# Attention and expert kernel: wider GpSimd sums, high parts from ScalarE, halved group sums, f32 rows for the first image

### Which function is being tuned?

```python
def reference(x, ...):            # x: (16, 128, 32, 32) f32, 1024 pixels an image
    # 1. attention over the pixels of an image, 4 heads of 32 channels
    xn = (x - run_mean) * rsqrt(run_var + 1e-5) * gamma + beta
    q, k, v = split(einsum('oc,bchw->bohw', qkv_w, xn) + qkv_b)
    attn = softmax(einsum('bnchw,bncyx->bnhwyx', q, k) / sqrt(128))
    x = x + out_w @ einsum('bnhwyx,bncyx->bnchw', attn, v) + out_b
    # 2. tokens (16, 1024, 128), linear attention in 8 heads of 16 channels
    t = tokens(x); y = layer_norm(t)
    k, v = head_norm(y) * w_k + b_k, head_norm(y) * w_v + b_v
    t = t + y + y @ (k.T @ v / N)                  # per head
    # 3. 8 experts of 128 -> 256 -> 128, each token in its best two
    y = layer_norm(t)
    p = softmax(y @ gate_w + gate_b); top two kept, the other weights are 0
    t = t + y + sum_e p[e] * (gelu(y @ W1[e] + b1[e]) @ W2[e] + b2[e])
    return t as (16, 128, 32, 32)
```

### Which lines change?

- GpSimd's sums of two key blocks are made of four operations of 512 columns (before: eight of 256), and GpSimd waits for the end of each of them, of each low part and of each normalisation before it goes on.
- The high parts of q and k are written by ScalarE from PSUM, ahead of the f32 copy; GpSimd makes only the low parts. For image 0 VectorE made two of the four pairs of parts; now GpSimd makes all low ones.
- The group sums, d, u and the squares' sums are made in two halves of four blocks.
- ScalarE, not VectorE, copies the gram matrix and what is derived from it. The head mask is multiplied into the value rows once at the start.
- The prefix counts over eight blocks are three doubling additions (before: eight in a chain); the slots of both choices are made in one operation.
- The row maxima of the first half of image 0 are taken from f32 products of the unsplit q and k, four heads at a time.
- For the last image two of the four sums are left out; TensorE adds those blocks itself.
- All places are chosen anew, with a second table for the iterations that prepare no further image.

```diff
-    AT = {'q0': 2, 'k0': 3, 'q1': 4, 'k1': 7, 'rank': 1, 't2_0': 8, 't2_1': 10, 'proj0': 11, 'proj1': 12, 'mrow1': 13, 'v0': 14, 'v1': 15, 'z2T0': 17, 'z2T1': 18, 'logits': 19, 'zT0': 23, 'zT1': 27, 'mrow0': 29, 'gram': 28, 'usum': 30, 'xn': 1, 'values1': 0, 'values0': 17, 'x_bias': 27, 'ln1': 10, 'z2': (12, 14, 15, 17), 'gexp': 20, 'ln0': 16, 'z': (19, 19, 20, 20), 'square': 22, 'ln_heads': 26, 'split': (2, 3, 5, 6), 'norm1': 6, 'norm0': 30, 'd16': 20, 'u': 23, 'scatter': (9, 11, 12, 14, 17, 17, 20, 24), 'max1': 12, 'max0': 28, 'kv1': 2, 'kv2': 4, 'kv3': 4, 'slot_numbers': 2, 'stats1a': 8, 'stats1b': 10, 'deviations1': 11, 'gate': (20, 23, 23, 23, 24, 24, 24, 24, 25, 25, 26, 26, 26, 26, 27, 29), 'prefix': (27, 27, 27, 27, 28, 28, 30, 31), 'stats0a': 11, 'stats0b': 12, 'deviations0': 17, 'gsum': 20, 'ss': 25, 'heads': 26, 'turn': 1, 'den_sum': 2, 'sum': (5, 9, 13, 19), 'den1': 5, 'den0': 21}
+    AT = {'q0': 2, 'k0': 3, 'q1': 4, 'k1': 7, 'rank': 1, 't2_0': 8, 't2_1': 10, 'proj0': 11, 'proj1': 12, 'mrow1': 14, 'v0': 13, 'v1': 16, 'z2T0': 17, 'z2T1': 18, 'logits': 20, 'zT0': 23, 'zT1': 27, 'mrow0': 29, 'gram': 28, 'usum': 30, 'xn': 0, 'values1': 0, 'values0': 17, 'x_bias': 27, 'ln1': 11, 'z2': (12, 14, 14, 15), 'gexp': 21, 'ln0': 16, 'z': (18, 18, 20, 21), 'square': 21, 'ln_heads': 26, 'split': (2, 3, 5, 6), 'norm1': 5, 'norm0': 29, 'd16': (20, 20), 'u': (22, 23), 'scatter': (8, 10, 11, 13, 16, 17, 22, 24), 'max1': 12, 'max0': 28, 'kv1': 2, 'kv2': 4, 'kv3': 5, 'slot_numbers': 4, 'stats1a': 8, 'stats1b': 10, 'deviations1': 11, 'gate': (20, 21, 23, 23, 24, 25, 25, 25, 26, 26, 26, 27, 27, 27, 27, 27), 'prefix': (27, 28, 30), 'stats0a': 11, 'stats0b': 12, 'deviations0': 17, 'gsum': (19, 20), 'ss': (22, 24), 'heads': 26, 'turn': 1, 'den_sum': 2, 'sum': (5, 9, 13, 19), 'den1': 5, 'den0': 21}
 
     LAG = {
         "den1": -1, "q0": 1, "k0": 1, "q1": 1, "k1": 1, "rank": -3, "t2_0": -2, "den0": 0, "t2_1": -2,
         "proj0": -1, "proj1": -1, "mrow1": 0, "v0": 1, "v1": 1, "z2T0": -2, "z2T1": -2, "logits": -2,
         "zT0": -1, "zT1": -1, "mrow0": 1, "gram": -1, "usum": -1,
     }
-    SHARED = {n: (AT[n], LAG[n]) for n in LAG}
-    PAIRS, SUM_PARTS = 4, 8
+    AFTER = dict(AT)
+    AFTER.update({'rank': 0, 't2_0': 9, 't2_1': 10, 'proj0': 11, 'proj1': 13, 'z2T0': 17, 'z2T1': 18, 'logits': 20, 'zT0': 23, 'zT1': 25, 'gram': 29, 'usum': 31, 'values1': 4, 'ln1': 11, 'z2': (12, 13, 14, 14), 'gexp': 21, 'ln0': 15, 'z': (18, 18, 20, 21), 'square': 21, 'ln_heads': 25, 'norm1': 5, 'd16': (21, 21), 'u': (22, 23), 'scatter': (8, 10, 11, 13, 16, 17, 22, 24), 'kv1': 2, 'kv2': 4, 'kv3': 5, 'slot_numbers': 3, 'stats1a': 9, 'stats1b': 10, 'deviations1': 11, 'gate': (20, 20, 21, 23, 23, 24, 25, 25, 25, 26, 26, 27, 27, 27, 27, 28), 'prefix': (27, 29, 30), 'stats0a': 11, 'stats0b': 12, 'deviations0': 19, 'gsum': (19, 20), 'ss': (22, 24), 'heads': 26, 'den1': 5})
+    PAIRS, SUM_PARTS = 4, 4
     SUMMED = (0, 1, 2, 3)
-    ORDER = sorted(SHARED, key=lambda n: SHARED[n][0])
-
-    OTHER_WEIGHTS_AT = max(AT[n] for n in ("q0", "k0", "q1", "k1")) + 1
+    LAST_SUMMED = (0, 1)
+
+    def summed_at(n):
+
+        return LAST_SUMMED if n == 2 * B - 1 else SUMMED
+
+    def table(pair, p):
+
+        return AT if 2 * pair + p < B else AFTER
+
+    def order(pair, p):
+
+        return sorted(LAG, key=lambda n: table(pair, p)[n])
...
+    FIRST_ROWS = tuple((12 + 2 * u, u) for u in range(8))
 
     def startup_rows(b, half):
 
         return b == 0 and half == 0
+
+    def row_banks(u):
+
+        return tuple(2 * ((2 * u + i) % 3) for i in (0, 1))
+
+    def pair_reduced(u, i):
+
+        slot = 2 * u + i - 3
+        return 2 * slot + 2 if slot >= 0 else 0
...
                 pool.wait_ge(raw_ready, 4 * b + c + 1)
-                g.tensor_copy(part[:, 0, which, cols], qk[:, par, which, cols]).then_inc(high_ready, 1)
-                pool.wait_ge(high_ready, parts_made(b, c))
+                pool.wait_ge(high_ready, 4 * b + c + 1)
                 g.tensor_tensor(part[:, 1, which, cols], qk[:, par, which, cols], part[:, 0, which, cols],
                                 ALU.subtract).then_inc(mid_ready, 1)
+                pool.wait_ge(mid_ready, parts_made(b, c))
...
                 width = NH * HALF // SUM_PARTS
                 for c in range(SUM_PARTS):
                     cols = slice(c * width, (c + 1) * width)
-                    last = g.tensor_tensor(even[:, cols], even[:, cols], odd[:, cols], ALU.add)
-                last.then_inc(summed, 1)
+                    piece = g.tensor_tensor(even[:, cols], even[:, cols], odd[:, cols], ALU.add)
+                    if c < SUM_PARTS - 1:
+
+                        piece.then_inc(part_summed, 1)
+                        pool.wait_ge(part_summed, (len(SUMMED) * n + i) * (SUM_PARTS - 1) + c + 1)
+                piece.then_inc(summed, 1)
+                pool.wait_ge(summed, len(SUMMED) * n + i + 1)
...
+                pool.wait_ge(norm_done, 2 * b + half + 1)
...
-                        if q == AT["d16"]:
-
-                            pool.wait_ge(gsum_ready, 2 * b + 2)
-                            g.tensor_tensor(grouped(d16[:, :, :]), grouped(z[:, :, :]), wide16(gsum[:, 1, :]),
-                                            ALU.subtract).then_inc(d_ready, 1)
-                        if q == AT["u"]:
-
-                            pool.wait_ge(rs_step, 5 * b + 5)
-                            g.tensor_tensor(grouped(u[:, :, 0:C]), grouped(d16[:, :, :]), wide16(rs16[:, 1, :]),
-                                            ALU.mult).then_inc(u_ready, 1)
-                    if q == AT["norm0"] and in_range(0, pair, p):
+                        for half in (0, 1):
+                            blocks = slice(4 * half, 4 * half + 4)
+                            if q == at["d16"][half]:
+
+                                pool.wait_ge(gsum_ready, 4 * b + 2 * half + 2)
+                                g.tensor_tensor(grouped(d16[:, blocks, :]), grouped(z[:, blocks, :]),
+                                                wide16(gsum[:, 1, :])[:, blocks], ALU.subtract).then_inc(d_ready, 1)
+                            if q == at["u"][half]:
+
+                                pool.wait_ge(rs_step, 5 * b + 5)
+                                g.tensor_tensor(grouped(u[:, blocks, 0:C]), grouped(d16[:, blocks, :]),
+                                                wide16(rs16[:, 1, :])[:, blocks], ALU.mult).then_inc(u_ready, 1)
...
+                    if b > 0 and name == "q0":
+
+                        for h in range(NH):
+                            act.wait_ge(stacked1[1 - par][h], 16 * STACK1_DMAS * ((b - 1) // 2 + 1))
+                    a.activation(part[:, 0, which, cols], ps[:, :], ACT.Identity,
+                                 bias=bqk[:, which:which + 1]).then_inc(high_ready, 1)
                     a.activation(qk[:, par, which, cols], ps[:, :], ACT.Identity,
                                  bias=bqk[:, which:which + 1]).then_inc(raw_ready, 1)
...
+                elif name == "gram":
+                    ps = from_shared(name, pair, p)
+                    a.activation(usum[:, :], ps[:, C:C + 1], ACT.Copy).then_inc(gram_out, 1)
+                    a.activation(kvw[:, 0, :], ps[:, 0:C], ACT.Copy, scale=kcol[:, 0:1]).then_inc(gram_out, 1)
+                    act.wait_ge(gram_out, 3 * b + 1)
+                    a.activation(udiag[:, :], ident[:, :], ACT.Copy, scale=usum[:, :]).then_inc(udiag_ready, 1)
+                    a.activation(kcc[:, :], usum[:, :], ACT.Identity, scale=kcol[:, 0:1], bias=kb_n[:, :])\
+                     .then_inc(gram_out, 1)
...
-            def first_parts():
-
-                for c in (2, 3):
-                    half, which = c // 2, c % 2
-                    cols = slice(half * HALF, (half + 1) * HALF)
-                    dve.wait_ge(raw_ready, c + 1)
-                    v.tensor_copy(part[:, 0, which, cols], qk[:, 0, which, cols]).then_inc(first_high, 1)
-                    dve.wait_ge(first_high, 2 * c - 3)
-                    v.tensor_tensor(part[:, 1, which, cols], qk[:, 0, which, cols], part[:, 0, which, cols],
-                                    ALU.subtract).then_inc(first_high, 1)
...
+            def first_maxima(u):
+
+                banks = row_banks(u)
+                for h in range(NH):
+                    if h % 2 == 0:
+                        dve.wait_ge(row_ready, 4 * u + h + 2)
+                    v.tensor_reduce(rowmax[:, 0, u % 2, h, u // 2:u // 2 + 1], bank[banks[h // 2] + h % 2],
+                                    AX.X, ALU.max).then_inc(row_used, 1)
...
+            def prefix(b, steps):
+
+                for k in steps:
                     if k == 0:
                         dve.wait_ge(gate_step, 16 * b + 15)
+                        ins = v.tensor_tensor(two_of[:, 2:, :], chosen[:, 1:, :], chosen[:, 0:BLK, :], ALU.add)
+                    elif k == 1:
+                        dve.wait_ge(prefix_step, 3 * b + 1)
```

(90 more changed lines are left out.)

186 lines of the change are left out of this document (87 added, 99 removed).

### What does the profiler show before the change?

One profiled execution on the slowest core, in us unless ns is written; L12 is line 12 of the kernel. 1 busy time (PEld: TensorE's weight loads), 2 busy tenths in 40 slices (PEclk: granted clock), 3 DMA queues, 4 the chain that ended last, 5 costly groups with the idle time before them and its releaser, 6 DMA issues.

```text
span 1964.9 us, 38139 instructions
## 1 busy us (share of the span) xinstructions
PE 1650.4 (84%) x11103; PEld 800.8 (41%) x11256; DVE 1359.4 (69%) x3701; ACT 1062.9 (54%) x1898; POOL 1434.3 (73%) x1779
## 2 busy tenths in 40 slices
PE   5998989898898989899898989988652889999934
PEld 2223334333333433333333333333242777777722
DVE  5567787878787887878788787877554545544435
ACT  1556556564645655565665656465421666766612
POOL 1576758797797979889797978878846577777720
PEclk8899999999999999999999999999955999999955
DMA  2202203030321303032130303120015454433369
GB/s 73 65 12 55 76 1 94 18 86 15 86 61 43 90 22 86 15 86 52 52 86 25 83 18 86 28 65 32 16 35 158 128 168 152 153 107 110 100 199 322
DMA packets 130824, 155.20 MB, mean 79 GB/s; under 512 B 19678, under 2 KB 93170, under 8 KB 130688
## 3 DMA queue, kind: packets, MB, share of 16 engines
q1 hardware_dynamic: 113408, 117.76, 21.6%
q0 software_dynamic: 16896, 35.69, 5.4%
q10 hardware_dynamic: 384, 0.00, 0.0%
HBM read 65.03 MB, written 55.84 MB: 62 GB/s over the span
## 4 chain that ended last, share of the span: by engine, by line
POOL 36%; PE 31%; issue 12%; DVE 10%; DMA 3%; SPq 3%; ACT 2%; POOLq 0%; DVEq 0%; another core or an unknown queue 0%; ACTq 0%
POOL arena L624 11%; POOL probs L624 9%; POOL sorted_scratch L610 9%; PE psum L1670 6%; PE psum L1683 6%; DVE rowmax L1198 4%; PE psum L1573 4%; PE psum L1620 4%; POOL part L602 3%; PE psum L1593 3%; DMA y_scratch<-avn,d_tile 2%; PE psum L1458 2%; POOL part L600 2%; SPq L530 1%; PE psum L1421 1%
## 5 line engine op out<-in xcount | busy, mean ns | idle before, releaser
L1198 DVE TENSOR_REDUCE rowmax<-psum 128x1 f32<-128x512 f32 x1024 | 670.5, 681 | 211.3 <-PE psum L1620 158.9
L1620 PE MATMUL psum<-arena 128*128 128x512 bf16 x872 | 323.4, 394 | 69.1 <-DVE rowmax L1198 54.4
L797 ACT ACTIVATE probs<-psum 128x1024 f32<-128x1024 f32 x256 | 251.1, 1021 | 191.4 <-PE psum L1576 191.4
L797 ACT ACTIVATE arena<-psum 128x1024 f32<-128x1024 f32 x256 | 252.8, 1021 | 182.7 <-PE psum L1576 182.6
L610 POOL DMA_INDIRECT sorted_scratch<-rows,slot_idx x256 | 250.9, 980 | 86.1 <-issue 70.6
L1573 PE MATMUL psum<-qk 32*128 32x512 f32 x2048 | 295.2, 646 | 6.0 <-ACT arena L797 2.0
L1620 PEld LDWEIGHTS psum<-arena 128*128 128x128 bf16 x1024 | 91.1, 100 | 490.5 <-DVE rowmax L1198 354.5
L624 POOL TENSOR_TENSOR probs<-probs 128x256 f32<-128x256 f32 x352 | 243.8, 731 | 14.2 <-PE psum L1593 14.0
L624 POOL TENSOR_TENSOR arena<-arena 128x256 f32<-128x256 f32 x352 | 243.7, 728 | 11.8 <-PE psum L1593 11.8
L687 POOL DMA_INDIRECT y_scratch<-xn,d_tile x136 | 132.3, 973 | 55.0 <-issue 49.8
L1670 PE MATMUL psum<-qk 128*128 128x256 f32 x544 | 151.1, 401 | 22.4 <-DVE qk L1335 16.4
(11 more groups left out here) (203 smaller groups left out, 2756.9 us busy)
## 6 DMA issues: line engine op xcount, KB each, us to landing
arena<-part SPq DMA_DIRECT2D x256, 128.0 KB, 2.8
qk<-sorted_scratch SPq DMA_DIRECT2D x136, 144.0 KB
probs<-y_scratch SPq DMA_DIRECT2D x64, 256.0 KB, 4.8
x_in<-in_x_dram SPq DMA_DIRECT2D x16, 512.0 KB, 3.5
x_res<-in_x_dram SPq DMA_DIRECT2D x16, 512.0 KB, 5.8
t_scratch<-t SPq DMA_DIRECT2D x16, 512.0 KB, 6.4
arena<-t_scratch SPq DMA_DIRECT2D x8, 1024.0 KB
out_dram<-probs SPq DMA_DIRECT2D x32, 256.0 KB, 5.2
```

Of the source, the lines that this page charges most:

```text
L797: a.activation(group[:, 2 * i:2 * i + 2, :].rearrange("p s n -> p (s n)"), st_pair[i], ACT.Exp, scale=float(C) ** -0.5).then_inc(exp_done, 1)
L1198: v.tensor_reduce(rowmax[:, half, kh, h, j:j + 1], ps[:, :], AX.X, ALU.max)\
L1620: t_.matmul(ps[:, :], qs1[:, par, h, qb * P:(qb + 1) * P], ks1[:, par, h, kh * HALF:(kh + 1) * HALF], start=True, stop=True)\
```

### How long did it take before?

| what | value |
|---|---|
| time, median of 3 | 1962.67 us (1961.45 to 1966.99) |
| the profiled execution's own time | 1966.66 us |
| span of the profile | 1964.9 us, 38139 instructions |
| mean granted TensorE clock | 0.925 |
| PE busy | 1650.4 us, 84% |
| POOL busy | 1434.3 us, 73% |
| DVE busy | 1359.4 us, 69% |
| ACT busy | 1062.9 us, 54% |
| largest shares of the chain that ended last | POOL 36%, PE 31%, issue 12%, DVE 10% |

### What did the forecast say?

GpSimd (83% busy, fixed order) and TensorE (91% busy) were taken to share the bound. Middle 58 us, start 5 and tail 3 made 1963 - 66 = 1897 us; predicted 1898 us, range 1872 to 1930.

### Faster or slower?

New time over old: 0.9755, so faster.

The changed kernel took 1915.62 us (median of 8 runs, 1911.86 to 1919.39) against 1962.57 us before (median of 8, 1958.53 to 1970.05): 47 us less, a ratio of 0.9755 with a 95% interval of 0.9737 to 0.9772.

The account below looks back on a forecast made before the run.

Parts of the forecast that it names:

- TensorE's wait for u: Steady middle: TensorE waits 21.2 us for u in eight images, 2.7 us an image, which it can get back.
- The 58 us for the middle: Steady middle: TensorE regains waits of 3.7 us an image; 3.6 us counted over 16 images gives 58 us.
- The wait for the sums: Steady middle: TensorE waits 8.5 us for the summed probabilities in eight images, 1.0 us an image, which it can get back.
- wider sums: GpSimd's sums: four 512-column additions with waits take about 5.1 us against 5.53, saving 3.5 us an image over eight sums.
- The casts and ScalarE's copy: High parts: four casts and waits leave GpSimd, 2.7 us an image; ScalarE, having slack, takes 4 x 0.70 us more.
- The forecast's warning on the other side: ScalarE's extra copies (4 x 0.70 us) and gram copies (1 us) delay TensorE each image: whole gain eaten, 1970 us; slower 0.04.
- stops being the bound: Steady middle: GpSimd, busy 83%, needs about 9 us less an image in all and no longer bounds the kernel.
- Halving d and u: GpSimd's d and u: two operations of 1.26 us against one of 1.93, twice, add about 1.2 us an image.
- head start: First half's group sums start earlier; with two scatters moved ahead of u, some 4 of GpSimd's 7.2 us wait return.
- Start and tail: Image 0's rows no longer wait for parts and stack, 5 us; the tail's own places give perhaps 3 us.

### Why was the prediction right in its direction and range, and where its sum was wrong?

The forecast was 1898 us, within 1872 to 1930, and faster at 92%; the kernel took 1915.62 us for 1962.57. The side and the range held. The sum did not: 66 us were forecast and 47 came. That it still fell inside the range is in part luck: the middle gave 27 us less than forecast and the tail 14 us more, and neither was in the forecast's sum.

**Main cause.** Of the 50.5 us between the two profiled executions 31.0 lie in the steady middle, where the time from the first to the last exponential fell from 1358.0 to 1327.0 us. What set the pace there was GpSimd's order of work, more than how much of it there is: when it reaches d, and when the summed probabilities are ready for TensorE. With eight operations a sum, as before, GpSimd was busy 888 us of 1070 for 840, and the kernel was no slower. Two things shortened what counts: two indirect stores moved from ahead of d to behind it, where GpSimd waits for u anyway, and ScalarE writing the high parts. With just these two and the squares one place earlier, the kernel before needed 1332.0 us for that stretch, 26.0 of the 31.0 us, and 1942.85 us in all for 1968.34 beside it. Each also shows alone: the kernel before took 1952.01 us for 1965.89 beside it with only the stores moved; the changed kernel took 1959.80 with only the stores put back, and 1931.18 with only the casts put back on GpSimd. The halved group sums, the gram copies on ScalarE, the shorter prefix and the other places had no run of their own; together they have the remaining 5 us, which is hardly more than the 3.6 us by which a kernel that differs from the changed one only at its end had this stretch shorter (1323.4).

**The term that failed: TensorE's wait for u.** The 58 us for the middle were TensorE's waits for u and for the sums, 3.7 us an image, nearly all returned. The wait for the sums did return: 8.5 us in eight images before, 0.7 after. The wait for u, priced at 2.7 us an image, did not: the profiles show 21.2 us in eight images before and 19.9 after. And 2.7 us was never there to be had. Both profiles lack 152 records of row maxima products, one of which stands just ahead of u's products, so that its time looked like a wait for u. TensorE's weight loads, whose records are complete, waited 10.9 us in eight images for u before and 12.3 after: 1.4 and 1.5 an image. What TensorE got back instead is in its waits for u and the row maxima together, 46.2 to 34.4 us, 1.5 us an image; with the sums' 1.0 that is close to the 2.3 us by which GpSimd's round became shorter (86.8 to 84.5), where 3.6 were forecast. Why the row maxima are waited for less was not tested.

**The sums.** The forecast gave wider sums 3.5 us of GpSimd's time an image. They are worth nothing here: with eight 256-column operations and no waits, as before, the changed kernel took 1911.62 us. The operation of 512 columns was sized well (about 1.28 us for an estimated 1.26), but its wait was priced at next to nothing: four of them with their waits took 5.33 us for the 5.1 of the forecast. A sum takes 5.42 us to the next operation for 5.49 before, and 6.13 for 5.67 where an indirect store follows, which starts 0.8 us behind a sum whose end is waited for.

**The casts and ScalarE's copy.** The forecast took 2.7 us an image off GpSimd and let ScalarE carry its 0.70 us copies for free. Putting the casts back made GpSimd's stretch from the first part to d 2.7 us longer, as forecast, but the stretch from u to the first part 1.4 us shorter, because the extra copy stands ahead of the f32 one that the low part waits for. What remained was a round of 85.6 us for 84.5, and 15.6 us in all; TensorE's wait for the sums is 13.5 us in eight images with the casts put back. The forecast's warning on the other side, that ScalarE's extra copy could eat the whole gain, named the right copy; it cost 1.4 us an image of that stretch and not the gain.

**GpSimd "stops being the bound".** It did not: moving its work about still moves the time, as the runs with the casts and the stores put back show. From d to u it takes 15.2 us for 14.6 before. Halving d and u cost less than forecast (2.08 and 2.10 us for 1.96 and 1.93, 0.3 us an image for 1.2). The halved group sums gave no head start, as d starts when GpSimd comes to it; they do keep a wait away, since with them whole and the stores and high parts changed GpSimd waited about 1.0 us an image for them. GpSimd's own wait ahead of u fell from 7.2 to 4.7 us because the stores fill it.

**Stores and squares together.** Put back in the changed kernel, ahead of d, the two indirect stores cost 44 us, and alone in the kernel before they gave 14. The changed kernel has its square one place earlier in ScalarE's order, so a late d holds ScalarE, then the exponentials, then TensorE: in one 4 us stretch TensorE was busy 0.97 us, and in the next its granted clock was 0.50 (1.2 GHz), where it had been 1.00 (2.4 GHz). That the square's place makes the difference is read from this trace; a run of the changed kernel with the stores put back and the square late was not made.

**Start and tail.** Forecast were 5 and 3 us. The start gave 2.9: the rows begin at 18.8 us for 24.1, and then VectorE's reductions set the pace. The tail gave 17.1, from 125.8 to 108.7 us between the last exponential and the experts' first store. With the middle's places and all four sums of the last image it took 119.7 us, so these two parts of the change are 11.0 of the 17.1. Nothing in the forecast had been read from the tail's rows, and in proportion that term was the most mis-sized of all.

**The waits that looked like a cost.** GpSimd's waits for its own sums look like overhead, and the forecast never asked what they keep away. Without them the kernel took 2166.38 us: an addition of 128x64 on VectorE then lasted 9.3 us at the median for 0.86, and the one looked at ended together with GpSimd's row of two sums and a product. The Trainium skill, page "SBUF — State Buffer", section "SBUF: two separate sides", says that a GpSimd operation and a VectorE operation with two SBUF inputs, where the GpSimd one reads SBUF, take one pair of ports as an exclusive lock, for the whole instruction. The trace agrees that VectorE stands; but it stood through some seven operations of GpSimd of 1.2 us, not through one, and that measurement decides. Whether the ports were kept or won again each time, and why eight operations of 256 columns leave room (0.35 us at the median) and four of 512 don't, stays open.

### What carries over to other kernels?

Where several engines each follow a fixed order, cut one engine's timeline at the points at which the others wait for it, and price a change only in the stretch that sets the round; work moved from there into a wait that is there anyway pays, though not always in full: 2.6 us of stores moved that way shortened the round by 1.1 us in one kernel and by 3.5 in the other. A place in one engine's order is tuned to the places of the others: the stores put back cost 44 us, where moving them had given 14. Before pricing a wait by its rows, count the records of the products around it, as a missing one reads as waiting. Before taking out a wait between an engine's own operations, look at what the engine that shares its access to SBUF does in that gap.

### What did the runs show of the hardware that was not expected?

- Four GpSimd additions of 128x512 f32 in a row without waits took 4.92 us, with waits for each 5.33 us; but unwaited ones kept a VectorE addition of 128x64 with two SBUF operands standing for 9.3 us at the median and 10.6 at most, across operation after operation. With a wait after each it was 0.86 us, and with 256-column operations and no waits 0.35 us. An operation of VectorE with one SBUF input (128x8 f32) was held too: 2.75 us in the mean for 0.52 with the waits and 0.20 in the kernel before.
- An indirect store issued by GpSimd after a wait for its own last sum starts 0.80 us after that sum, and 0.16 us after it without the wait. A low part or another sum starts 0.08 us after a waited one.
- A stall of TensorE of about 3 us (busy 0.97 of 4 us) was followed by a granted clock of 0.50 in the next 4 us stretch, so that a late input was paid for twice. A stretch in which it was busy 1.93 of 4 us later in the same run was followed by 1.00.
